# Two attentions in one run on TensorE, behind the scores and V of two graphs

**Profiler page.** How to read it: one execution, slowest core, us unless ns; L and a number is a source line. 1 busy time by engine, 2 the same in 40 slices (tenths; PEclk the granted TensorE clock), 3 DMA queues, 4 the chain that set the end, 5 groups by cost and what they waited for, 6 DMA issues and landing times.

```text
span 869.9 us, 13912 instructions
## 1 busy us (share of the span) xinstructions
PE 863.3 (99%) x4909; PEld 788.1 (91%) x4909; DVE 605.1 (70%) x1593; ACT 495.8 (57%) x948; POOL 649.0 (75%) x481
## 2 busy tenths in 40 slices
PE   9999999999999999999999999999999999999997
PEld 6989899898998989999898998989989899998997
DVE  5866757677676776767767676776767667677686
ACT  5755746556465554655647465564655546556453
POOL 4998877878778778787778778787787887877531
PEclk9999999999999999999999999999999999999999
DMA  8242625336152351624426253361524516244141
GB/s 317 74 154 74 216 75 164 104 106 210 49 183 84 124 192 50 214 92 124 152 83 208 75 170 98 107 208 49 188 80 128 187 59 207 100 127 140 37 146 49
DMA packets 47013, 113.10 MB, mean 130 GB/s; under 512 B 5216, under 2 KB 5472, under 8 KB 42720
## 3 DMA queue, kind: packets, MB, share of 16 engines
q1 hardware_dynamic: 46944, 112.22, 39.7%
HBM read 78.64 MB, written 33.55 MB: 129 GB/s over the span
## 4 chain that ended last, share of the span: by engine, by line
PE 99%; DVE 0%; issue 0%; POOLq 0%; POOL 0%; DVEq 0%
PE vs_psum L472 30%; PE vs_psum L488 21%; PE vs_psum L463 19%; PE q_psum L463 15%; PE out_psum L505 3%; PE out_psum L500 3%; PE out_psum L508 3%; PE vs_psum L398 1%; PE q_psum L385 0%; PE out_psum L385 0%; PE out_psum L503 0%; PE vs_psum L374 0%; PE q_psum L378 0%; PE out_psum L378 0%; DVE stats L968 0%
## 5 line engine op out<-in xcount | busy, mean ns | idle before, releaser
L741 POOL TENSOR_TENSOR x_lo<-xT_raw,x_hi 128x1024 fp32r<-128x1024 f32 x61 | 145.9, 2402 | 82.1 <-ACT x_hi L574 61.9
L772 POOL TENSOR_TENSOR t_lo<-t_sum,t_hi 128x1024 fp32r<-128x1024 f32 x62 | 148.1, 2400 | 37.9 <-ACT t_hi L582 37.9
L630 ACT ACTIVATE x_rows<-x_rows,shift,rstd 128x512 f32<-128x512 f32 x126 | 102.8, 817 | 126.1 <-DVE shift L982 126.0
L472 PE MATMUL vs_psum<-moving_hi,x_hi 128*128 128x384 f32 x512 | 171.7, 335 | 0.0
L472 PE MATMUL vs_psum<-moving_lo,x_hi 128*128 128x384 f32 x512 | 171.5, 335 | 0.0
L472 PE MATMUL vs_psum<-moving_hi,x_lo 128*128 128x384 f32 x512 | 171.4, 335 | 0.0
L778 POOL TENSOR_TENSOR moving_lo<-tmp,moving_hi 128x512 fp32r<-128x512 f32 (+1 forms) x96 | 119.1, 1263 | 40.1 <-ACT moving_hi L595 40.1
L488 PE MATMUL vs_psum<-moving_hi,x_lo 128*128 128x256 f32 x512 | 144.5, 282 | 0.0
L488 PE MATMUL vs_psum<-moving_lo,x_hi 128*128 128x256 f32 x512 | 144.3, 282 | 0.0
L488 PE MATMUL vs_psum<-moving_hi,x_hi 128*128 128x256 f32 x512 | 143.6, 281 | 0.0
L595 ACT ACTIVATE moving_hi<-tmp 128x512 fp32r<-128x512 f32 (+1 forms) x128 | 77.6, 609 | 75.3 <-DVE tmp L883 74.9
(11 more groups left out here) (138 smaller groups left out, 1993.0 us busy)
## 6 DMA issues: line engine op xcount, KB each, us to landing
xT_raw<-xT SPq DMA_DIRECT2D x32, 1024.0 KB, 5.5
x_rows<-rows SPq DMA_DIRECT2D x128, 256.0 KB, 3.7
y_rows<-x_rows SPq DMA_DIRECT2D x127, 256.0 KB, 2.9
adj<-adjT SPq DMA_DIRECT2D x32, 256.0 KB, 4.2
wqk_raw<-wqkT SPq DMA_DIRECT2D x4, 512.0 KB, 5.1
w_raw<-w SPq DMA_DIRECT2D x1, 1024.0 KB, 12.3
y_rows<-x_rows SPq DMA_DIRECT2D x2, 128.0 KB, 1.9
```

The lines of the kernel that those rows point to most:

```text
L472: mm = nc.tensor.matmul(vs_psum[:, E % 2, V0:V0 + LEFT], data[:, slot, i, E % PACK, :], mov[:, i, 0:3, :], start=(n == 0), stop=(n == 3 * ...
L630: nc.scalar.activation(x_rows[:, E % RING, :], x_rows[:, E % RING, :], ACT.Identity, bias=shift[:, c:c + 1], scale=rstd[:, c:c + 1]).then_ ...
L741: nc.gpsimd.tensor_tensor(x_lo[:, g % 3, 2 * part:2 * part + 2, :, :], xT_raw[:, 2 * part:2 * part + 2, :, :], f32(x_hi[:, g % 3, 2 * part ...
L772: nc.gpsimd.tensor_tensor(t_part(t_lo, u, g, 2 * part), t_sum[:, 2 * part:2 * part + 2, :, :], f32(t_part(t_hi, u, g, 2 * part)), ALU.subt ...
```

**Old kernel.**

| | before |
|---|---|
| median of 3 runs | 871.6 us (871.39 to 872.0) |
| profiled execution, its time | 872.06 us |
| profiled execution, its span | 869.9 us |
| PE busy | 863.3 us (99%) |
| DVE busy | 605.1 us (70%) |
| ACT busy | 495.8 us (57%) |
| POOL busy | 649.0 us (75%) |
| chain that ended last | PE 99%, all others 0% |
| granted TensorE clock | 0.998 |

**Reference program.**

```python
output = jnp.einsum('bni,io->bno', feature, weight)      # V
q = jnp.einsum('bni,io->bno', feature, wq)
k = jnp.einsum('bni,io->bno', feature, wk)
alpha = jnp.einsum('bno,bmo->bnm', q, k)                 # scores
alpha = jnp.maximum(alpha, 0.0) * (graph != 0).astype(alpha.dtype)
alpha = jax.nn.softmax(alpha, axis=1)
gnn = jnp.einsum('bnm,bmo->bno', alpha, output)          # attention
y = _layernorm(x + gnn, axis=-1)                         # eps 1e-5
```

**Change tried.** In units of eight graphs TensorE now leaves out the attention behind the first graph of a pair (graphs 2 and 3, 4 and 5, 6 and 7 of the unit, counted from 0) and runs two attentions behind the second. ScalarE's writes of `v_hi` and `probs_hi` of the second graph wait for the first of these two attentions, which reads the same slot. VectorE does no residual in the second graph of a pair and two in the first of the next (the second of them ahead of `split_v`, with its statistics behind it), and three are left for the beginning of the next unit. GpSimd's `rstd` moves with them, ahead of its splits. The first and the last unit keep their order.

```diff
--- before.py
+++ after.py
@@ -59,6 +59,15 @@
 
     def unit_of(g):
         return (g + 1) // 2
+
+    def paired(u, e):
+
+
+        return 0 if len(UNITS[u]) == 1 or e < 2 else 1 + e % 2
+
+    def second(E):
+        u = unit_of(E // PACK)
+        return paired(u, E - elements(u)[0]) == 2
 
     def q_block(E):
         g = E // PACK
@@ -562,7 +571,10 @@
                         left(E)
                     else:
                         left(E)
-                        attend(E - 1)
+                        if paired(u, e) == 2:
+                            attend(E - 2)
+                        if paired(u, e) != 1:
+                            attend(E - 1)
             attend_last()
 
         @block.scalar
@@ -598,6 +610,9 @@
                 act.wait_ge(left_summed, E + 1)
                 act.wait_ge(right_summed, E + 1)
                 act.wait_ge(alpha_done, E + 1)
+                if second(E):
+
+                    act.wait_ge(out_summed, E - 1)
                 nc.scalar.activation(v_hi[:, E % 2, :], vs_psum[:, E % 2, V0:V0 + D], ACT.Copy).then_inc(v_hi_done, 1)
 
             def split_last_v(columns):
@@ -814,8 +831,10 @@
                 before = elements(u - 1)
                 more = u < LAST
                 g = 2 * u + 1
-                inverse_deviation(before[-2])
+                if u > 1:
+                    inverse_deviation(before[-3])
                 if u == 1:
+                    inverse_deviation(before[-2])
 
                     inverse_deviation(before[-1])
                     for which in BLOCKS:
@@ -828,6 +847,8 @@
                 else:
                     if more:
                         sum_t(g, 0)
+                    inverse_deviation(before[-2])
+                    if more:
                         sum_t(g, 1)
                     inverse_deviation(before[-1])
                     if more:
@@ -857,11 +878,14 @@
                                 sum_t(g, n)
                         if e == 4:
                             sum_t(g, 3)
+                    if e >= 4:
+                        inverse_deviation(here[e - 3])
+                    if u < LAST - 1:
                         if e in (4, 5):
                             split_x(g, e - 4)
                         if e in (6, 7):
                             split_t(g, e - 6)
-                    if e >= 2:
+                    if e == 2 or (e > 2 and u == LAST):
                         inverse_deviation(here[e - 2])
             for E in elements(LAST)[-2:]:
                 inverse_deviation(E)
@@ -1024,6 +1048,11 @@
                     make_mask(0)
                 else:
                     before = elements(u - 1)
+                    if u > 1:
+                        residual(before[-3])
+                        statistics(before[-3])
+                        mean_variance(before[-3])
+                        add_eps(before[-3])
                     residual(before[-2])
                     statistics(before[-2])
                     mean_variance(before[-2])
@@ -1070,6 +1099,30 @@
                 for e, E in enumerate(here[2:], 2):
                     if E == ELEMENTS - 1:
                         continue
+                    pair = paired(u, e)
+                    if pair and e > 2:
+
+                        if pair == 1:
+                            residual(here[e - 3])
+                        mask_scores(E)
+                        if e >= 4:
+                            find_shift(here[e - 4])
+                        find_max(E)
+                        if pair == 1:
+                            statistics(here[e - 3])
+                        invert_sum(E)
+                        if pair == 1:
+                            mean_variance(here[e - 3])
+                        split_probs(E)
+                        if pair == 1:
+                            add_eps(here[e - 3])
+                            residual(here[e - 2])
+                        split_v(E)
+                        if pair == 1:
+                            statistics(here[e - 2])
+                            mean_variance(here[e - 2])
+                            add_eps(here[e - 2])
+                        continue
                     mask_scores(E)
                     if e >= 4:
                         find_shift(here[e - 4])
```

**Estimate beforehand.** TensorE was taken to bound the kernel from end to end, busy 863.3 of 869.9 us. The sum was 871.6 - 1.0 for the rate + 0.7 for a few waits = 871.3 us, range 869.8 to 875.8 us.

**Effect.** Change in run time: +0.42%.

The changed kernel takes 875.33 us (875.12 to 875.81, 6 runs) against 871.8 us of the kernel before (6 runs): 3.5 us more, a ratio of 1.0042 with a 95% interval of 1.0029 to 1.0055. The profiled execution has a span of 873.3 us against 869.9 us. One execution of one experiment, the profiled one, took 4922.38 us, so its trace cannot be read and that kernel was run a second time.

A forecast was written before the change was run, and what follows sets the result against it.

The forecast's parts named there:

- the lateness of graph 7: Pair's second graph: softmax and V come 0.4 to 0.5 us later from pair to pair, about 1.1 us by the eighth.
- VectorE's and GpSimd's delays are taken up by their idle time in the products: Product steps: delays of VectorE and GpSimd fit into their idle time there; no size of its own.
- the sum: Whole kernel: 871.6 - 1.0 for the rate + 0.7 for a few waits, 871.3 us, the same within 0.2%.
- A few waits: TensorE's new waits, 0.7 us in the sum; otherwise TensorE just about doesn't wait.
- The slack of 1.2 us: t_lo ends at 311.78, TensorE wants it for product 5 at 312.99; about 1.1 of the 1.2 us goes.
- The gain of the pairing: Matmul rate: 15 to 30 ns for each of 45 pairs, 0.7 to 1.35 us in all; 1.0 in the sum.
- the step from narrow to wide matmuls: Attention's start: some 14 ns dearer for each attention; two in one run have one such step for two graphs.
- The rival in the prediction: t_lo 0.4 us late in each of 14 units, 5.6 us, less 1.0: 876.2 us; slower had a chance of 0.34.

**Why the prediction was wrong.**

The forecast was 871.3 us, no change; measured were 875.33 us, against 871.8 us before, 0.42% slower. The time lies in the stated range, but on its slower side, which had a chance of 0.34. In this section product 5 is the third of the seven product steps in the first half of a unit, behind products 6 and 7, and graph 7 is the eighth and last of a unit. `t_hi` and `t_lo` are the high and low parts of an operand of those products.

**The main cause lies in the last unit.** That unit has four graphs, so its 14 product steps take 0.72 us each instead of 1.36 us. In the changed kernel VectorE begins it with three rounds of residual and statistics, before with two. All deferred work of the unit of eight ahead of it falls on VectorE there. VectorE's residual of graph 7 comes 2.73 us later in that unit, TensorE waits three times for VectorE, and the unit takes 31.10 instead of 28.52 us. With only the unit ahead of it paired, the kernel took 874.04 us and the last unit 31.10 us; with only that unit unpaired, it took 873.62 us, run again 872.83 us, and the last unit 28.53 us.

**The step that failed: "VectorE's and GpSimd's delays are taken up by their idle time in the products".** No row stood beside it. For the long units it holds for VectorE: in the kernel before, in the unit whose end the forecast had read, VectorE is idle for 1.93 us between two sums of the products.

```profile
321.35 0.69 DVE L883 TENSOR_TENSOR tmp<-q_psum,tmp 128x512 f32<-128x512 f32 x1 [1.93 <-PE q_psum L463]
```

It does not hold for the last unit, where TensorE's product steps are half as long and VectorE has the same work left over. Of the 2.73 us, 1.04 us is the lateness of graph 7, and 1.7 us is the third round of residual and statistics. With that round put back into graph 7's stage the last unit lost 0.94 us instead of 2.58 us. The three-round beginning stood in the diff; the sum had no term for its price in the last unit.

**The lateness of graph 7 was sized rightly, its cost was not.** The estimate was that graph 7's work, and with it t_hi, comes about 1.1 us later, and that this leaves a little of the 1.2 us by which t_lo was early for product 5, so that TensorE just about doesn't wait. Measured: t_hi 1.04 us later, and the weight load of product 5 waited 0.17 us in the unit that begins at 307.93 us and up to 0.3 us in the 14 units that had the wait. "A few waits" were priced at 0.7 us; this one cost 1.22 us, as the kernel with t_hi moved ahead of graph 7 showed (units 1 to 15: 791.23 instead of 792.45 us). The slack of 1.2 us was counted to the start of the matmul at 312.99 us, but the wait stands at its weight load, which started at 312.76 us in the kernel before. So 0.98 us lay between the end of t_lo (311.78 us) and the load. In the changed kernel the load that waited began 0.12 us behind the end of t_lo; taken off, that leaves 0.86 us, an estimate from the two traces, and a delay of 1.04 us is too much by 0.18 us, where 0.17 us was measured.

**The gain of the pairing was mis-sized.** It was forecast as 0.7 to 1.35 us, from matmul durations of 396 against 389 ns. With both losses taken away, by leaving the last unit of eight unpaired and moving t_hi ahead of graph 7, the kernel took 871.53 us, a ratio of 0.9999 (0.9991 to 1.0008). The stretch of scores, V and attentions was 0.23 us shorter in units 1 to 15 together, of which 14 were paired. The attention between products 6 and 7, which still waited for its PSUM slot in two units, was 0.29 us longer, so nothing was left of the gain. Durations were the wrong rows. What counts is the distance between starts: an attention between two graphs takes 0.70 us, and in a pair the first takes 0.70 and the second 0.69 us, so a run of two saves some 0.01 us. Nor do the longer durations go away in a pair, as they would if they belonged to the step from narrow to wide matmuls: between 200 and 400 us the second and third matmul of an attention lasted 395 and 397 ns on average, before 396 and 396 ns. The Trainium skill, "Perfetto Trace Analysis", section "Tensor Engine Instruction (MATMUL, LD_WEIGHTS)", says that the reported end of a matmul is computed and not observed. No run here shows how the end comes about. What the traces show is that the duration does not measure the pace: matmuls of 512 columns that start 0.22 to 0.24 us apart are recorded as 389 to 397 ns long, and one behind an idle stretch as 0.50 us.

**The rival in the prediction** named t_lo alone for the slower side (0.4 us in 14 units, 5.6 us in all, 876.2 us). Its time was close by luck: its mechanism made only 1.22 us, and the larger part, 2.58 us in the last unit, was not in it.

**What to carry to other kernels.**

When a change defers work of an engine off the critical path to the next stage, look at every kind of next stage, above all the first and the last with their smaller sizes, and add up the deferred work against the stage's own length. A stage in the middle with 1.93 us of idle time says nothing of one that has half the TensorE work. Take what a reordering of matmuls may gain from the distances between their starts, and count a slack to the start of the weight load, where the wait stands.

**What the runs showed of the hardware that was not expected.**

When t_lo, the low part that product 5 needs, comes just too late, part of TensorE's loss is not a gap but a slower pace, and some of it lies ahead of the wait. Matmuls of the changed kernel, a unit where the weight load of product 5 waited 0.17 us for t_lo:

```profile
311.37 0.40 PE L472 MATMUL q_psum<-t_hi,s_hi 128*128 128x512 f32 x1
311.61 0.39 PE L472 MATMUL q_psum<-t_lo,s_hi 128*128 128x512 f32 x1
311.83 0.39 PE L472 MATMUL q_psum<-t_hi,s_lo 128*128 128x512 f32 x1
312.06 0.40 PE L472 MATMUL q_psum<-t_hi,s_hi 128*128 128x512 f32 x1
312.30 0.39 PE L472 MATMUL q_psum<-t_lo,s_hi 128*128 128x512 f32 x1
312.53 0.40 PE L472 MATMUL q_psum<-t_hi,s_lo 128*128 128x512 f32 x1
312.76 0.40 PE L472 MATMUL q_psum<-t_hi,s_hi 128*128 128x512 f32 x1
```

Product 7 takes 1.39 us here (311.37 to 312.76), where the kernel before has 1.36 us (311.63 to 312.99), although the wait for t_lo stands only at the load of the last of these matmuls, which is product 5's first. In five of the 14 units with the wait products 7 and 5 took 1.39 us each. In seven others product 7 stayed at 1.36 to 1.37 us and product 5's own step took 1.43 to 1.46 us; in the last two, where the attention ahead of them had waited for its PSUM slot as well, the two steps took 1.41 and 1.46 us. With t_hi moved ahead of graph 7, and so t_lo early, product 5 was back at 1.36 us in every unit and product 7 at 1.35 to 1.37 us in all but one.

The attention ahead of product 7 took 0.70 us in the five units instead of 0.68 us. That is not t_lo's doing: with t_lo early it still took 0.68 to 0.70 us in all units but two of 1 to 15. Why these matmuls are slower was not tried.
